# Row maxima placed from ScalarE's DMA queue, stack copies in one run, router products one place later

### What does this kernel compute?

```python
# layer norm over channels (twice), then attention along s for each column i
scores = jnp.einsum('bsihd,btihd->bihst', Q, K) / math.sqrt(HEAD_DIM)
attn = jax.nn.softmax(scores, axis=-1)
vals = jnp.einsum('bihst,btihd->bsihd', attn, V)
x = x + (G * vals).reshape(b, s, i, TOTAL) @ Wo + bo
# layer norm, router, two of eight experts per token
logits = tokens @ router_w.T
rw, re = top_k(softmax(logits), 2)          # rw divided by its sum
h = gelu(tokens @ w1[e] + b1[e], approximate=False)
y = h @ w2[e] + b2[e]                       # out = tokens + sum of rw * y
```

### Which lines change?

Each 4 KB placement of maxima is issued by ScalarE right after its own copy to `max_t`, no longer by SyncE. SyncE issues the twelve stack copies of a group in one run, where two came before a placement and ten after it. TensorE makes the value products of column 2 ahead of the router's logits, and VectorE reads the logits after the gating of column 1.

```diff
@@ SyncE
-            def place_maxima(g, pair, n):
-                cut = slice(pair * TOK // 2, (pair + 1) * TOK // 2)
-                sp.wait_ge(ring_act, n)
-                sp.dma_start(stack[3 * HD:STACK_ROWS, g % 2, 0, :, cut], max_t[:, cut]).then_inc(max_in[pair], 16)
...
-            place_maxima(0, 0, act_read.prologue("MT01"))
...
             def iteration(g):
-                place_maxima(g, 1, act_read.of(g, "MT23"))
                 if g + 2 < GROUPS:
                     sp.wait_ge(ring_dve, dve_read.of(g, "K1"))
                     if g + 4 < GROUPS:
                         load(g + 4)
                     sp.wait_ge(sexp_ready, COLS * (g + 1))
-                    build_stacks(g + 2, 0, EARLY_DMAS)
-                if g + 1 < GROUPS:
-                    place_maxima(g + 1, 0, act_read.of(g, "MT01"))
-                if g + 2 < GROUPS:
-                    build_stacks(g + 2, EARLY_DMAS, STACK_DMAS)
+                    build_stacks(g + 2, 0, STACK_DMAS)
@@ ScalarE
+            def place_maxima(g, pair, n):
+                cut = slice(pair * TOK // 2, (pair + 1) * TOK // 2)
+                act.wait_ge(ring_act, n)
+                act.dma_start(stack[3 * HD:STACK_ROWS, g % 2, 0, :, cut], max_t[:, cut]).then_inc(max_in[pair], 16)
...
                     maxima("MT23", 1, count("MT23"))
+                    place_maxima(g, 1, act_read.of(g, "MT23"))
                     exponentials(g, 1)
...
                     maxima("MT01", 0, count("MT01"))
+                    place_maxima(g + 1, 0, act_read.of(g, "MT01"))
                 if here:
                     gates(g, 2)
@@ VectorE
                     project_qk("K1", g, high("K1"))
+                if here:
+                    gate_values(g, 1)
                 if 2 <= g < GROUPS + 3:
                     logits_read(g)
-                if here:
-                    gate_values(g, 1)
@@ TensorE
                 feature("K1")
+                if here:
+                    attend_values(2)
                 if 2 <= g < GROUPS + 3:
                     logits_item(g)
-                if here:
-                    attend_values(2)
                 next_scores(1)
```

More of the change, by code:

```diff
@@ L246, in metaformer_block @@
         STACK_DMAS = 3 * QUAD
-        EARLY_DMAS = 2
         BLANK_AT_ONCE = 5
@@ L681, in _ @@
             maxima("MT01", 0, filled.prologue("MT01"))
+            place_maxima(0, 0, act_read.prologue("MT01"))
             for g in range(GROUPS + 5):
```

### What does the profiler show before the change?

The page is one execution under the profiler, slowest core; times in us unless marked ns, Lnnn a source line. Parts: engine busy times, 40 slices in busy tenths (PEclk is TensorE's granted clock), DMA queues, the critical chain, the costliest instruction groups (busy, mean ns, idle before and its releaser), DMA issues.

```text
span 929.5 us, 25117 instructions
## 1 busy us (share of the span) xinstructions
PE 794.3 (85%) x8805; PEld 653.0 (70%) x8805; DVE 712.0 (77%) x1993; ACT 612.8 (66%) x1451; POOL 610.2 (66%) x697
## 2 busy tenths in 40 slices
PE   3799799999999999998989999898722999989984
PEld 2567677777777777777767777676511988988884
DVE  4678778897888888888898988988582766767673
ACT  2276566766677676676767766576421889888884
POOL 5426465447787677866768676677464777777775
PEclk9599899999999999999999999999755999999998
DMA  3364345445565545645445564444732333333330
GB/s 83 86 148 100 91 118 144 116 99 131 147 178 148 142 119 145 158 123 149 111 110 131 132 160 114 107 104 112 214 98 68 88 104 104 106 106 104 96 77 20
DMA packets 108266, 108.97 MB, mean 117 GB/s; under 512 B 15953, under 2 KB 75320, under 8 KB 108145
## 3 DMA queue, kind: packets, MB, share of 16 engines
q1 hardware_dynamic: 70657, 75.81, 33.0%
q0 software_dynamic: 9056, 17.14, 6.2%
q10 hardware_dynamic: 28432, 14.43, 5.6%
HBM read 27.15 MB, written 29.43 MB: 61 GB/s over the span
## 4 chain that ended last, share of the span: by engine, by line
PE 35%; DVE 25%; issue 10%; DMA 9%; ACT 7%; SPq 6%; POOL 6%; ACTq 0%; DVEq 0%; POOLq 0%
SPq L306 6%; POOL out_dram L517 4%; PE bank L1171 4%; PE bank L1163 4%; DMA out_dram<-result,rows_in 4%; PE bank L1156 4%; PE bank L1127 4%; PE bank L1219 3%; PE bank L1174 3%; DMA stack<-max_t 3%; DVE qk_parts L796 3%; PE bank L1129 3%; PE bank L1128 3%; PE bank L1188 3%; DVE row_max L801 2%
## 5 line engine op out<-in xcount | busy, mean ns | idle before, releaser
L517 POOL DMA_INDIRECT out_dram<-result,rows_in x155 | 153.5, 990 | 58.6 <-issue 39.3
L801 DVE TENSOR_REDUCE row_max<-bank 128x8 bf16<-128x1024 f32 x128 | 155.9, 1218 | 39.7 <-PE bank L1156 39.7
L446 POOL TENSOR_TENSOR rstd<-var_eps,pow_half 128x8 f32<-128x8 f32 (+1 forms) x36 | 55.0, 1528 | 197.9 <-DVE var_eps L772 171.9
L569 ACT ACTIVATE prob<-bank 128x1024 f32<-128x1024 f32 x128 | 131.2, 1025 | 62.9 <-PE bank L1163 62.1
L482 POOL DMA_INDIRECT placed<-payload,row_of x128 | 128.8, 1006 | 40.2 <-issue 35.8
L542 ACT ACTIVATE qk_parts<-bank 128x512 bf16<-128x512 f32 x128 | 76.5, 598 | 82.9 <-PE bank L1129 79.3
L796 DVE TENSOR_TENSOR qk_parts<-bank,qk_parts 128x512 bf16<-128x512 f32 x128 | 87.5, 684 | 40.0 <-ACT qk_parts L542 39.2
L698 ACT ACTIVATE act_h<-bank,pair_w 128x128 f32<-128x128 f32 x310 | 96.8, 363 | 16.3 <-PE bank L1377 15.7
L1127 PE MATMUL bank<-t_hi,w_hi 128*128 128x512 f32 x192 | 91.9, 479 | 16.9 <-DVE qk_parts L796 11.3
L1377 PE MATMUL bank<-in_t,pair_w 128*128 128x128 f32 x620 | 96.3, 279 | 0.2
L1388 PE MATMUL bank<-w_pairs,act_h 128*128 x620 | 95.3, 276 | 0.1
(11 more groups left out here) (155 smaller groups left out, 2055.9 us busy)
## 6 DMA issues: line engine op xcount, KB each, us to landing
stack<-qk_parts SPq DMA_DIRECT2D x384, 128.0 KB
placed<-blank ACTq DMA_DIRECT2D x31, 332.5 KB
rows_in<-placed SPq DMA_DIRECT2D x155, 66.5 KB
xres<-in_x_dram SPq DMA_DIRECT2D x32, 256.0 KB, 2.7
out_dram<-result,rows_in POOLq DMA_INDIRECT x155, 2.3
placed<-payload,row_of POOLq DMA_INDIRECT x128, 3.4
b_pairs<-blank SPq DMA_DIRECT2D x1, 1777.8 KB
stack<-max_t SPq DMA_DIRECT2D x64, 4.0 KB
```

Of the source, the lines that this page charges most:

```text
L517: nc.gpsimd.indirect_dma_start(out_rows, bass.IndirectOffsetOnAxis(ap=rows_in[:, t % RING_IN, NUMBER:ROW].bitcast(I32), axis=0), result[:, ...
L569: nc.scalar.activation(prob[:, c % 2], score_exp, ACT.Exp, scale=SCALE).then_inc(prob_ready, 1)
L801: nc.vector.tensor_reduce(row_max[:, c, :], score_max, AX_X, ALU.max).then_inc(max_done, 1)
```

### What were the times without the change?

| | |
|---|---|
| measured runs | 932.32 us median (929.93 to 932.71) |
| profiled execution | 931.26 us, span 929.5 us |
| PE (TensorE matmul) busy | 794.3 us, 85% of the span |
| DVE (VectorE) busy | 712.0 us, 77% |
| ACT (ScalarE) busy | 612.8 us, 66% |
| DMA queue q1 | 75.81 MB, 33.0% of 16 engines' span |
| chain that ended last | PE 35%, DVE 25%, issue 10%, DMA 9%, ACT 7%, SPq 6%, POOL 6% |
| SPq L306 (stack copies) in that chain | 6% |
| DMA into `stack` from `max_t` in that chain | 3% |

### Did it help?

The edit cost 4.0% of the run time.

The changed kernel took 970.23 us (967.58 to 977.29) against 932.52 us for the kernel before in the same comparison: the ratio is 1.0399, with a 95% interval of 1.0348 to 1.0449. It is 37.7 us slower. The profiled execution of the changed kernel is the slowest of its four runs (977.29 us), so differences between the two traces (spans of 975.5 and 929.5 us) add up to some 8 us more than the medians do.

What follows compares the result with a forecast made beforehand. The pipeline of groups was taken as bound by a ring of short waits on ScalarE, VectorE and the placements of the maxima; 0.4 + 0.4 - 0.5 = 0.3 us in each of 32 iterations, about 9 us, gave 923 us, range 911 to 935.

Steps and rivals of the forecast that it cites:

- All three terms of the sum: Per iteration: 0.4 us gained on placement waits, 0.4 us on the router's wait, 0.5 us lost, mainly to ScalarE's added issues.
- SyncE's order holds the second placement back, and ScalarE can send it at once.: Columns 2 and 3: placement stood behind ten stack copies, 333.93 to 341.74 us; from ScalarE it goes once data are there.
- Half of TensorE's wait for placements comes back, 0.4 us an iteration.: TensorE's weight loads waited 8.3 us for placements in about ten iterations; half was expected back, 0.4 us an iteration.
- The router's wait is filled, 0.4 us an iteration, 13 us in all.: Router products waited 5.8 us for VectorE in 200 us; value products first fill most of it, 0.4 us an iteration.
- ScalarE's issues cost 0.38 us each, of which 0.4 us an iteration may be lost.: Two more DMAs an iteration on ScalarE, 0.38 us each; reciprocals of column 2 and VectorE's gating delayed, perhaps 0.4 us lost.
- The opposite case that the prediction gave: Both issues on ScalarE's path every iteration (24 us), at most half of 16 us gain: about 940 us; slower had chance 0.19.

### Why was the prediction wrong?

The forecast was 923 us, faster by about 9 us; the kernel became 37.7 us slower, 970.23 us. The direction was wrong, and the time lies far outside the range of 911 to 935 us. All three terms of the sum failed: ScalarE's new issues cost 28.8 us where 0.4 us an iteration, 13 us, were allowed; the placements, where a gain of 13 us was counted, brought a loss, 7.9 and 4.8 us by the two parts that were undone; and the router brought at most 3.4 us of its 13 us.

**The main cause is ScalarE's time to issue the placements, above all where it stands ahead of work that VectorE waits for.** With idle DMAs of the same form issued by ScalarE at the same places, and everything else as in the kernel before, the time rose by 28.8 us (933.23 to 961.98 us), while the wait of TensorE's matmuls for placements hardly moved (9.4 to 11.1 us). With the one behind the copy of the first maxima moved behind ScalarE's two reciprocal activations, 18.9 of these came back (943.09 us).

The way of the loss differs between two kinds of iteration. About every fourth one chooses experts on VectorE. In these the issue holds ScalarE for 0.63 us and its reciprocals start 0.7 us late; VectorE, in its fixed order, idles ahead of the gating, which multiplies by them; and the operations of the choice behind the gating slide under GpSimd's products, where one took 1.08 us instead of 0.29 us. From one copy of the first maxima to the next such an iteration took 21.06 us before (from 156.13 to 177.19 us) and 23.04 us after (from 157.20 to 180.24 us). With the idle DMA moved behind the reciprocals, eight of them became 12.9 us shorter in sum, back to the level of the kernel before; less idle time (6.6 us) and shorter operations of the choice (5.5 us) make up nearly all of it. A plain iteration, without a choice, took 18.04 us before and 18.73 us after. There the move gave back only 4.2 of 16.6 us over 23 iterations, though VectorE's idle time ahead of the gating fell in them from 21.3 to 3.2 us. So most of the loss in plain iterations comes with the issues by another way, which no run here took apart: it may be the issue for columns 2 and 3, ahead of exponentials, or any time that ScalarE loses.

Step by step:

- *SyncE's order holds the second placement back, and ScalarE can send it at once.* That was right: from the copy of the maxima to the issue of this placement 50.3 us passed in all 32 iterations before, 1.0 us after, and SyncE's copies fell from 6% of the chain to nothing.
- *Half of TensorE's wait for placements comes back, 0.4 us an iteration.* This failed. The wait of TensorE's weight loads for the second placement did go, from 8.0 us to nothing. But most of the wait before was for the first placement, 13.1 of 21.2 us, and that one got slower: 47.6 us. The wait of the matmuls went from 9.4 to 34.6 us. Two causes were tried, each by undoing one thing in the changed kernel. With the ten copies held back again until the maxima are copied, the time fell by 7.9 us (to 962.36 us): SyncE's old order had kept the first placement clear of the bulk of the copies. With the fourteen loads of expert weights issued by SyncE in place of ScalarE, it fell by 4.8 us (to 965.4 us, with ranges that overlap), and the longest waits in the iterations with these loads from 4.3 to 2.7 us: that the placement stood behind them on ScalarE's queue is likely, and its worth in time is not clear of noise. The prediction had named the sharing with the copies and not priced it, and it had not looked at what else ScalarE's queue carries, though the row from which it took its issue time was one of these very loads.
- *The router's wait is filled, 0.4 us an iteration, 13 us in all.* With this reordering alone the kernel took 928.73 us against 932.12 us, ratio 0.9972 (0.9931 to 1.0014). The wait went (16.7 to 3.3 us between 50 and 640 us), and the value products then waited for their exponentials (13.8 to 24.7 us). An idle row ahead of one operation was counted as a gain without asking how long before it the operation put in its place is ready. Even the row that was read said little: the exponentials ended 0.08 us before the router's start, so of the 0.41 us of idle time there the exchange could fill 0.08 us at most.
- *ScalarE's issues cost 0.38 us each, of which 0.4 us an iteration may be lost.* Right in kind, too small in size, and the largest part of the outcome. The issue of this form takes 0.63 us, ScalarE waits 0.7 us in front of the reciprocals, and the loss is 28.8 / 32 = 0.9 us an iteration. The 0.38 us were read from a DMA of another form, a load of weights, while the chain that was read has SyncE's issue of this very placement at 0.70 us. The place was named (the reciprocals and VectorE's gating behind them, in iterations with router work on VectorE), and there the loss was 1.6 us an iteration, 12.7 us over eight; that the choice behind the gating gets longer when it slides, and that plain iterations lose as well, was not seen. Nor is the loss in proportion to the issue's length: issues of 0.27 us at the same places cost 22.1 us.

The opposite case that the prediction gave, both issues on ScalarE's path in every iteration and some 940 us in the end, named the right direction, with a price that was too small by the longer issue, the slower landings and the missing router gain. Its sum does not come out either: the two gains add up to 0.8 x 32 = 25.6 us and not 16 us, and 24 us less half of 16 us give 948 us.

The four parts as measured, 28.8 + 7.9 + 4.8 - 3.4 = 38.1 us, come close to the 37.7 us. They come from runs on two different bases, the last two are not clear of noise, and no run undid two of them together, so that they agree this well is partly luck; it says that no large part is missing, not that each is exact.

On the two sides of the placement's way the Trainium skill can be read beside the traces. Its page "DMA: Bandwidth & Descriptors", section "Issuing engines are not separate DMA queues", says that DMAs from several engines run interleaved on the same 16 engines, and that issuing from another engine saves only sequencer time, usually little beside the DMA. The trace agrees with the first half: the 4 KB placement took 6.02 us beside the copies. It agrees with the second half too as far as the DMA goes, 0.63 us of issue beside those 6.02 us; but the time saved on SyncE was spent on ScalarE, where two issues cost 0.9 us an iteration. The page "GPSIMD Engine Reference", section "1. Specifications", says that GpSimd's interfaces to SBUF are shared with VectorE and contend with VectorE's instructions that have two inputs in SBUF. The trace agrees: `eq_rank`, with two such inputs, took 1.08 us under GpSimd's product, while the reduction L888, with one input, took its usual 0.28 us under the product ahead of it (240.00 to 241.03 us).

### What carries over to other kernels?

Moving a DMA's issue to an engine that computes is paid with that engine's time at that place in its order: look at what stands directly behind the issue and who waits for it, take its length from an issue of the same form, and test it alone with an idle DMA of the same form before the real one is moved. A small transfer that someone waits for also needs its queue and its neighbours checked: what else does the new queue carry, and did the old queue's order keep larger transfers back until it was through? And an idle row ahead of an operation is a gain only if what is put there is ready by then in most iterations.

### What was not expected of the hardware?

An issue's length on ScalarE differed with the form of its DMA in these runs: 0.27 us for 4 KB from 8 partitions into one block of DRAM, 0.63 us for the same bytes onto one partition of SBUF, 0.38 us for a weight load.

Behind a long wait for a placement TensorE also ran at a lower granted clock. The stretches 243 to 248, 248.2 to 253 and 254 to 260 us of the kernel after (columns: stretch, length, busy us and count of each engine, granted clock, DMA share, GB/s):

```profile
243.00:248.00 5.00, 1.36 (x13) 0.88 (x10) 4.11 (x9) 1.86 (x5) 4.36 (x8) 0.89 1.10 219
248.20:253.00 4.80, 4.80 (x37) 3.88 (x41) 3.24 (x9) 2.85 (x5) 2.48 (x3) 0.50 0.86 215
254.00:260.00 6.00, 6.00 (x73) 5.14 (x71) 5.63 (x23) 3.61 (x8) 0.00 (x0) 1.00 0.00 1
```

TensorE was busy for 1.36 of 5.00 us while it waited; then the granted clock was 0.50, that is the lower level of 1.2 GHz, for the 4.8 us that follow, with the eight score products at 1.03 us where they took 0.62 us at full clock. Over the iterations with weight loads (219 to 499 us) the mean granted clock was 0.95, and 1.00 in the same iterations of the kernel before (215 to 469 us); TensorE's matmuls were busy for 248.5 us in the one and 238.1 us in the other, with nearly as many records (2956 and 2970). What this adds to the time in the end was not measured by itself.
